# One-core attention and ternary layer: the last block's softmax sums as columns, out-projection per head

## The diff under test

It concerns the last pair. For its last block (block 3) the probabilities are added up on VectorE and GpSimd only to its 14th unit (j = 13); the totals so far and the last two units go to TensorE as weights against a column of ones, so that the sums of 128 queries come out as one column for each head and each of the four tiles of queries. The separate sum event, the turning, the spreading and the division of o are gone for this block. The copied, undivided o is projected with Wo per head (64 rows each) into four half banks, and VectorE adds each head's product of a tile, times the reciprocal column, to x. The transposed sum of the other pairs (yT) is turned and added to x earlier, at step 34. Of the order, the quantised turns of blocks 1 and 2 go to steps 35 and 42, the measuring of block 2 goes ahead of block 1's clip, block 3's measuring goes to step 43, and the bias of block 2 is added behind it, at step 45.

```diff
...
 
 
 LAST_EVENTS = {
-    27: ("qturn", 0, 0), 28: ("prod", 0, 0), 34: ("qturn", 0, 1), 36: ("prod", 0, 1), 46: ("qturn", 0, 2),
-    48: ("prod", 0, 2), 49: ("qturn", 0, 3), 50: ("prod", 0, 3),
+    27: ("qturn", 0, 0), 28: ("prod", 0, 0), 34: ("xturn", 0, 3), 35: ("qturn", 0, 1), 36: ("prod", 0, 1),
+    41: ("heads", 0, 3), 42: ("qturn", 0, 2), 48: ("prod", 0, 2), 49: ("qturn", 0, 3),
+    50: ("prod", 0, 3),
 }
+
+LAST_ADDED = PER_BLOCK * BLOCKS - 3
 
 
 LAST_ROOTS = {18: (0,), 26: (1,), 34: (2,), 45: (3,)}
 LAST_WORK = {
     16: ("measure", 0), 19: ("invert", 0), 21: ("measure", 1), 22: ("round", 0), 24: ("clip", 0), 27: ("invert", 1),
-    29: ("round", 1), 31: ("clip", 1), 32: ("measure", 2), 35: ("invert", 2), 37: ("round", 2), 39: ("clip", 2),
-    45: ("measure", 3), 46: ("invert", 3), 47: ("round", 3), 48: ("clip", 3),
+    29: ("round", 1), 31: ("measure", 2), 32: ("clip", 1), 35: ("invert", 2), 37: ("round", 2), 39: ("clip", 2),
+    43: ("measure", 3), 45: ("bias", 2), 46: ("invert", 3), 47: ("round", 3), 48: ("clip", 3),
 }
 LAST_HELP = {
     20: ("normalise", 0), 23: ("probe", 0), 28: ("normalise", 1), 30: ("probe", 1), 36: ("normalise", 2),
     38: ("probe", 2), 46: ("normalise", 3), 47: ("probe", 3),
 }
 PER_PAIR = {"k": BLOCKS, "q": BLOCKS, "v": TILES // 4, "shift": BLOCKS, "sum": BLOCKS, "out": BLOCKS,
-            "qturn": 0, "prod": 0}
+            "qturn": 0, "prod": 0, "xturn": 0, "sums": 0, "heads": 0}
+AT_THE_END = ("qturn", "prod", "heads")
 EVENT_KINDS = tuple(PER_PAIR)
 
 
...
     if u in table:
         kind, rel, arg = table[u]
 
-        if (now + rel).exists and not (kind == "v" and (now + rel).parity):
+        of = now + rel
+        at_the_end = of.is_last and arg == BLOCKS - 1 and kind in ("sum", "out")
+        if of.exists and not (kind == "v" and of.parity) and not at_the_end:
             return [(kind, now + rel, arg)]
     if pair.is_last and s in LAST_EVENTS:
         kind, rel, arg = LAST_EVENTS[s]
...
                 wait(eng, acc_shared, shared_count(pair, b, ACC_POOL[b]))
             wait(eng, acc_pool, pair.count(ACC_POOL_PAIR, ACC_POOL0[b] + ACC_POOL[b]))
 
+        def head_banks():
+
+            return ((st_ps[1][:, 0, :], A, (0, 1)), (st_ps[1][:, 1, :], B, (0, 1)), (st_ps[0][:, 1, :], A, (2, 3)),
+                    (o_ps, B, (2, 3)))
+
+        def added_up(pair, u):
+
+            b, j = UNIT[u]
+            return j > 0 and not (pair.is_last and b == BLOCKS - 1 and j > LAST_ADDED)
+
+        def acc_ready_to(eng, pair, j):
+
+            wait(eng, acc_shared, shared_count(pair, BLOCKS - 1, j))
+            wait(eng, acc_pool, pair.count(ACC_POOL_PAIR, ACC_POOL0[BLOCKS - 1] + j))
+
         def wait_probs(eng, pair, u):
 
             b, j = UNIT[u]
...
 
             for t in range(s - 1, s - 1 - UNITS, -1):
                 got = events_at(pair, t) if t >= 0 else events_at(pair + -1, t + UNITS)
-                if got and got[0][0] not in ("qturn", "prod"):
+                if got and got[0][0] not in AT_THE_END:
                     return got[0]
 
         def before_prev(n):
...
         def last_bank(kind, arg):
 
             if kind == "out":
-                return o_ps if arg == BLOCKS - 1 else misc
+                return misc
             return max_ps[("qturn", "prod").index(kind)]
 
         def spare(e):
...
 
             def event(kind, pair, arg, before):
 
+                if kind == "heads":
+                    pe.wait_ge(o_copied, BLOCKS * PAIRS)
+                    pe.wait_ge(probs_done, UNITS * PAIRS)
+                    for to, h, rs in head_banks():
+                        rows = slice(HEAD * h, HEAD * (h + 1))
+                        for r in rs:
+                            at = slice(P * r, P * (r + 1))
+                            mm = pe.matmul(to[:, at], o_raw[rows, at], wo_sb[pair.parity][rows, :], start=True,
+                                           stop=True, skip_group_check=True)
+                        mm.then_inc(filled["heads"], 1)
+                    return
                 if kind in ("qturn", "prod"):
 
                     pe.wait_ge(max_taken, PAIRS * ITEMS)
                     wait(pe, drained[kind], arg or None)
                     if kind == "prod":
                         pe.wait_ge(drained["qturn"], arg + 1)
-                elif before and not (kind == "out" and pair.is_last and arg == BLOCKS - 1):
+                elif before:
                     event_gone(pe, *before)
                 if kind in ("k", "q"):
                     project(kind, pair, arg)
...
 
                     pe.wait_ge(drained["out"], BLOCKS * (PAIRS - 2) + arg + 1)
                     to = last_bank(kind, arg)
-                    if arg == BLOCKS - 1:
-                        pe.wait_ge(o_copied, BLOCKS * PAIRS)
                     for r in range(PER_BLOCK):
                         at = slice(P * r, P * (r + 1))
                         pe.matmul(to[:, at], yT[:, BLOCK * arg:BLOCK * (arg + 1)][:, at], ident[:, :],
...
                         wait(pe, wo_in[pair.parity], wo_loads(pair))
                     pe.matmul(misc[:, :], wo_sb[pair.parity][:, :], o_norm[:, :], start=True, stop=True
                               ).then_inc(filled["out"], 1)
+                elif kind == "xturn":
+                    pe.wait_ge(drained["out"], BLOCKS * (PAIRS - 1))
+                    for r in range(PER_BLOCK):
+                        at = slice(P * r, P * (r + 1))
+                        mm = pe.transpose(misc[:, at], yT[:, BLOCK * arg:BLOCK * (arg + 1)][:, at], ident[:, :])
+                    mm.then_inc(filled["xturn"], 1)
                 elif kind == "qturn":
                     pe.wait_ge(quant_done, arg + 1)
                     for r in range(PER_BLOCK):
...
                                    probs[u % RING][:, h, c0:BLOCK], start=(j == 0), stop=last,
                                    skip_group_check=True)
                 mm.then_inc(values_done, 1)
+
+            def end_sums(pair, part):
+
+                first, b = UNIT0[BLOCKS - 1], BLOCKS - 1
+                if part == 0:
+                    acc_ready_to(pe, pair, LAST_ADDED)
+                    pe.wait_ge(probs_done, UNITS * PAIRS - 1)
+                    for r in range(PER_BLOCK):
+                        for h in (A, B):
+                            pe.matmul(st_ps[0][:, 0, PER_BLOCK * h + r:PER_BLOCK * h + r + 1],
+                                      acc[b % 2][:, h, P * r:P * (r + 1)], ones[:, 0:1], start=(r == 0 and h == A),
+                                      stop=False, skip_group_check=True)
+                j = LAST_ADDED + 1 + part
+                wait_probs(pe, pair, first + j)
+                for r in range(j - PER_BLOCK * b, PER_BLOCK):
+                    for h in (A, B):
+                        mm = pe.matmul(st_ps[0][:, 0, PER_BLOCK * h + r:PER_BLOCK * h + r + 1],
+                                       probs[(first + j) % RING][:, h, P * r:P * (r + 1)], ones[:, 0:1], start=False,
+                                       stop=(part == 1), skip_group_check=True)
+                if part == 1:
+                    mm.then_inc(filled["sums"], 1)
 
             pe.wait_ge(consts, 1)
             for n, e in enumerate(BEFORE):
...
                         of, v = unit_before(now, u, ago)
                         if of.exists and (now.exists or u == 0):
                             values(of, v)
+                            if of.is_last and v >= UNITS - 2:
+                                end_sums(of, v - (UNITS - 2))
                 for kind, of, arg in events_at(pair, s):
                     event(kind, of, arg, prev_event(pair, s))
 
...
                                                  op0=ALU.add, op1=ALU.add).then_inc(drained["out"], 1)
                     else:
                         dve.tensor_tensor(yT[:, at], misc[:, :], yT[:, at], ALU.add).then_inc(drained["out"], 1)
+                elif kind == "xturn":
+                    ts = slice(PER_BLOCK * arg, PER_BLOCK * (arg + 1))
+                    dve.wait_ge(filled["xturn"], 1)
+                    dve.tensor_tensor(x_sb[:, ts, :], misc.rearrange("p (t d) -> p t d", d=DIM), x_sb[:, ts, :], ALU.add
+                                      ).then_inc(drained["xturn"], 1)
+                elif kind == "heads":
+                    dve.wait_ge(filled["sums"], 1)
+                    link(dve.reciprocal(rec[:, 0:2 * PER_BLOCK], st_ps[0][:, 0, 0:2 * PER_BLOCK]))
+                    dve.wait_ge(drained["xturn"], 1)
+                    for n, (bank_of, h, rs) in enumerate(head_banks()):
+                        dve.wait_ge(filled["heads"], n + 1)
+                        for r in rs:
+                            x_t = x_sb[:, PER_BLOCK * arg + r, :]
+                            ins = dve.scalar_tensor_tensor(out=x_t, in0=bank_of[:, P * r:P * (r + 1)],
+                                                           scalar=rec[:, PER_BLOCK * h + r:PER_BLOCK * h + r + 1],
```

(15 more changed lines are left out.)

## The computation

```python
h = layernorm(x)
q, k, v = h @ Wq, h @ Wk, h @ Wv            # 16 heads of 64
logits = q @ k.T / 8 + causal mask          # per head, 2048 x 2048
o = softmax(logits) @ v                     # per head
x = x + concat(o) @ Wo + bo
y = layernorm(x)
y = clip(round(y / scale), -127, 127) * scale
out = x + y @ (ternary_weight - 1).T + bias
```

## The kernel as it stood

| what | us |
|---|---|
| time, median of 3 runs (lowest to highest) | 894.7 (894.62 to 894.81) |
| time of the profiled execution | 896.31 |
| span of the profiled execution | 894.6 |
| TensorE matmul busy in the span | 847.4 (95%) |
| VectorE busy in the span | 750.0 (84%) |
| GpSimd busy in the span | 499.5 (56%) |
| ScalarE busy in the span | 421.7 (47%) |
| mean of a 128x128 VectorE operation of the row maxima (line 926) | 0.279 |

### Its profile

One profiled execution on the slowest core, in us unless ns is written; L12 is line 12 of the kernel. 1 busy time (PEld: TensorE's weight loads), 2 busy tenths in 40 slices (PEclk: granted clock), 3 DMA queues, 4 the chain that ended last, 5 costly groups with the idle time before them and its releaser, 6 DMA issues.

```text
span 894.6 us, 12867 instructions
## 1 busy us (share of the span) xinstructions
PE 847.4 (95%) x3929; PEld 502.7 (56%) x3929; DVE 750.0 (84%) x1759; ACT 421.7 (47%) x624; POOL 499.5 (56%) x474
## 2 busy tenths in 40 slices
PE   4898989999999999999999999999999999999975
PEld 3555555556566555556565555656656555555533
DVE  7777988888987988889887889879888898868885
ACT  4544443455445444445544544454544544345661
POOL 5755536654567356655367545665466544675660
PEclk9999999999999999999999999999999999999995
DMA  3211120101102120111101011011101012010000
GB/s 87 47 25 27 25 83 1 45 13 25 24 13 51 24 72 2 29 28 25 25 13 39 13 48 48 12 46 25 25 1 39 13 24 72 13 25 1 12 12 23
DMA packets 20228, 26.25 MB, mean 29 GB/s; under 512 B 3264, under 2 KB 11456, under 8 KB 19648
## 3 DMA queue, kind: packets, MB, share of 16 engines
q1 hardware_dynamic: 20160, 25.44, 11.1%
HBM read 3.28 MB, written 1.05 MB: 5 GB/s over the span
## 4 chain that ended last, share of the span: by engine, by line
PE 69%; DVE 17%; issue 6%; POOL 4%; ACT 4%; DMA 0%; DVEq 0%; ACTq 0%; POOLq 0%
PE o_ps L680 19%; PE max L643 14%; PE st L662 11%; PE st L659 11%; DVE part_max L920 4%; PE misc L617 3%; POOL acc L1214 3%; ACT probs L804 2%; PE misc L592 2%; DVE acc L947 1%; PE misc L567 1%; PE misc L554 1%; DVE acc L951 1%; DVE recip L895 1%; DVE misc L903 1%
## 5 line engine op out<-in xcount | busy, mean ns | idle before, releaser
L1214 POOL TENSOR_TENSOR acc<-acc,probs 128x512 f32<-128x512 f32 (+5 forms) x256 | 339.4, 1326 | 209.1 <-ACT probs L804 194.4
L804 ACT ACTIVATE probs<-st 128x1024 f32<-128x1024 f32 (+1 forms) x320 | 281.1, 896 | 352.6 <-PE st L662 351.0
L920 DVE TENSOR_REDUCE part_max<-max 128x1 f32<-128x512 f32 x384 | 254.3, 683 | 42.8 <-PE max L643 38.5
L680 PE MATMUL o_ps<-probs,v 128*64 128x512 f32 (+3 forms) x1280 | 271.4, 542 | 4.3 <-POOL probs L1189 2.1
L951 DVE TENSOR_TENSOR acc<-acc,probs 128x512 f32<-128x512 f32 (+1 forms) x192 | 161.5, 841 | 2.4 <-POOL probs L1189 1.2
L680 PEld LDWEIGHTS o_ps<-probs,v 128*64 128x64 f32 x1280 | 76.5, 135 | 131.9 <-issue 87.6
L1210 POOL TENSOR_TENSOR acc<-probs 128x512 f32<-128x512 f32 (+2 forms) x32 | 54.5, 1704 | 93.4 <-ACT probs L804 93.4
L1189 POOL TENSOR_SCALAR_AFFINE_SELECT probs<-probs 128x256 f32<-128x256 f32 x128 | 61.8, 483 | 52.2 <-ACT probs L804 51.8
L925 DVE TENSOR_REDUCE part_max<-max 128x1 f32<-128x256 f32 (+1 forms) x188 | 76.5, 407 | 9.2 <-PE max L643 8.5
L926 DVE CUSTOM_DVE_ANT_0 junk<-max,mask_qk 128x128 f32<-128x128 f32 x252 | 70.4, 279 | 5.3 <-PE max L643 4.3
L659 PE MATMUL st<-qx_1a,kx_1a 128*128 128x512 f32 (+2 forms) x160 | 60.2, 376 | 0.0
(11 more groups left out here) (199 smaller groups left out, 1345.0 us busy)
## 6 DMA issues: line engine op xcount, KB each, us to landing
v<-xn SPq DMA_DIRECT2D x4, 1024.0 KB, 5.7
kx_0a<-kx_0a SPq DMA_DIRECT2D x16, 128.0 KB, 2.3
kx_0b<-kx_0b SPq DMA_DIRECT2D x16, 128.0 KB, 2.3
kx_1a<-kx_1a SPq DMA_DIRECT2D x16, 128.0 KB, 2.3
kx_1b<-kx_1b SPq DMA_DIRECT2D x16, 128.0 KB, 2.3
x_sb<-in_L_attn_x SPq DMA_DIRECT2D x4, 256.0 KB, 3.3
qy_0a<-qx_0a SPq DMA_DIRECT2D x8, 128.0 KB
qy_0b<-qx_0b SPq DMA_DIRECT2D x8, 128.0 KB
```

Of the source, the lines that this page charges most:

```text
L680: mm = pe.matmul(o_ps[HEAD * h:HEAD * (h + 1), c0:BLOCK], v_sb[pair.parity][:, j, HEAD * h:HEAD * (h + 1)], probs[u % RING][:, h, c0:BLOCK ...
L804: act.activation(probs[u % RING][:, :, c0:BLOCK], st_ps[u % 2][:, :, c0:BLOCK], ACT.Exp, scale=SCALE).then_inc(probs_done, 1)
L920: dve.tensor_reduce(part_max[:, b, row, ch:ch + 1], logits[:, :], AX.X, ALU.max).then_inc(max_taken, 1)
L1214: pool.tensor_tensor(to[:, :, c0:BLOCK], to[:, :, c0:BLOCK], probs[u % RING][:, heads, c0:BLOCK], ALU.add).then_inc(acc_pool, 1)
```

## Timing with the edit

Run time stayed within half a per cent, up by 0.16%.

The changed kernel took 897.12 us (median of 20 runs, 894.15 to 899.17); the kernel before took 895.4 us in 20 runs beside them. The ratio is 1.0016, with a 95% interval of 1.0009 to 1.0023: the change made the kernel 1.4 us slower (0.0016 of 895.4). The profiled execution took 897.73 us, with a span of 896.0 us beside 894.6 before.

The account below looks back on a forecast made before the run. A serial tail bounds the end: last units, then VectorE and TensorE by turns. x complete 3.9 to 5.7 us sooner, 0.8 given back, 0.6 gained earlier: 3.7 to 5.5 us faster, so 890.3 us, between 888.6 and 892.7.

Parts of the forecast that it names:

- The measuring ahead of the clip takes most of ScalarE's wait.: Last units: early block 2 measuring removes most of ScalarE's 1.45 us variance wait; less 0.69 for the turned sum, 0.6 gained.
- 28 weight loads, at 0.12 us each.: End of kernel: fourteen column matmuls for block 3's sums are 28 loads on TensorE, 3.4 us in all.
- the strongest way to be slower: End: clock falls before the column loads, 28 at 0.26 us, heads at low clock: about 895.8; slower by over 0.2%: 0.05.
- another mishap: Last units: the reordered units also lose 1.2 us, which with the fallen clock ends the kernel at 897.0 us.
- The heads: End: eight matmuls take twice 1.16 us at full clock or twice 2.07 at low; VectorE's additions end some 0.6 behind.
- The bias of block 2 between the measuring and the inversion: End: block 2's bias, 0.69 us, between block 3's measuring and inversion, beside ScalarE's later table load: 0.8 us given back.
- Reckoned were 867.5: End: the column sums start near 867.5 us and, with last values of 0.44 us between, stand at about 871.3.

## Afterwards

### Why the prediction was wrong

The prediction was 890.3 us, 4.4 us faster than the kernel before; the kernel became 1.4 us slower, at 897.12 beside 895.4. It got the mechanism of the end partly right and the effect of the new order the wrong way round.

**The main cause.** The change puts the measuring of block 2 ahead of the clip of block 1 on VectorE. With these two put back, and everything else of the change kept, the kernel took 893.24 us, 0.9973 of the kernel before: this one swap costs 3.9 us and turns a gain of 2.4 us (0.0027 of 895.33) into a loss. What it does is seen in the lengths of two stretches of the traces (us; columns are the matmuls with a column of ones that now make the softmax sums; the landmark is the start of the two exponentials ahead of ScalarE's table load, at 853.40 us before the change and at 853.27 after it):

| kernel | landmark to first column | columns and last values | landmark to x complete |
|---|---|---|---|
| before the change | none | none | 26.62 |
| before the change, with the swap alone | none | none | 27.34 |
| changed | 16.65 | 6.84 | 27.33 |
| changed, old order of measuring and clip | 15.02 | 4.26 | 23.11 |
| changed, inversion two steps earlier | 14.64 | 4.14 | 22.62 |
| changed, two useless matmuls in the idle time | 16.19 | 5.26 | 25.29 |

Of the 4.22 us by which the old order brings x forward in the traces, 1.63 come from an earlier start of the columns and 2.58 from faster columns.

**"The measuring ahead of the clip takes most of ScalarE's wait."** This step, counted as 0.6 us gained with the turned sum already taken off, failed. The 1.45 us wait for the variance did go, but the root that it makes possible has to be inverted by VectorE before ScalarE can normalise with it, and that inversion came later, not earlier: the root started at 856.54 us, the inversion at 863.18, which is 9.91 us after the landmark, where it is 7.16 with the old order put back. The clip's place was not the difference, since it stands ahead of the inversion in both orders. VectorE runs the same list of operations up to the inversion in both, without a wait, but with the swap the list takes 13.56 us (849.62 to 863.18) against 10.80. Six of its operations took 1.46 to 1.70 us and ran beside additions on GpSimd, with the old order three (1.41 to 1.66); other operations of the same kinds took 0.42 to 0.76, the clip's first one 1.50 in the one trace and 0.42 in the other. With the wait for the variance gone, two of GpSimd's additions (at 859.25 and 861.44) come ahead of the inversion that with the old order come behind its start. That these additions stretch VectorE's operations is read from the traces; no run takes them away. ScalarE waited 3.32 us for the result of the inversion, with the exponential of unit 37 behind the normalisation in its queue (unit 37 is the third from last of the pair). The Trainium skill's page "TensorE: Matmul & The Clock Gate", section "Part 1: The HAM clock gate", states that ScalarE's queue is strictly first in, first out. This trace agrees: the scores of unit 37 were done by 863.5, and their exponential began at 865.74. The operation that the turned sum adds to VectorE at step 34 was not the main cause: with it kept and the order put back, the wait was 0.53 us, and with the swap in the kernel before, which lacks it, 2.84.

**"28 weight loads, at 0.12 us each."** This term was mis-sized, and is the larger part of the loss. The count was right; the loads took 0.23 us each, because the clock had fallen from 2.4 to 1.2 GHz before the first of them. TensorE had been idle for 2.13 us, waiting for the late exponential. With that idle time filled by two matmuls whose product nobody reads, and the wait of ScalarE left at 3.32 us, the first sixteen loads took 1.99 instead of 3.58 us, and the kernel 894.78 us. With thirteen of the fourteen column matmuls left out it took 891.27: the loads stand on the path one by one, ahead of the last values and the copy of o. The prediction named this end as the strongest way to be slower: 895.8 us with the clock fallen before the columns (the terms that it states add up to 895.5), 897.0 if the reordered units lost 1.2 us as well. That this lies so near 897.12 is in part luck, since its load of 0.26 us measured 0.23 and its heads of 4.14 us took 2.23. It gave slower by over 0.2% a chance of 0.05, and within 0.2%, where the result lies, 0.08. It laid the fall of the clock to the column loads, counted as idle, and the late units to another mishap; it didn't see that the new order itself would empty TensorE, ahead of the loads, and so make both.

**Two prices of one swap.** In the kernel before the change the swapped order alone cost 1.3 us (ratio 1.0014, 1.0003 to 1.0025). There the sums are streamed past the weights only after VectorE's last additions, and the clock stood at 0.50 when they began, with the swap (871 to 873 us) and without it (872 to 873); only the later start is paid. In the changed kernel the same stall costs 3.9 us, because weight loads follow it.

**What held.** The heads (the eight projections of o with Wo, one per head and tile) and the additions to x took 3.84 us from the last column to x complete; the prediction had 3.0 at the full clock and 4.8 at the low one. At the low clock, where they ran, two misses nearly cancel: the heads took 2.23 us instead of 4.14, and VectorE's additions ended 1.67 us behind TensorE instead of 0.6. The bias of block 2 between the measuring and the inversion cost 0.66 us (from x complete to the inversion 2.44 us, before 1.78); the prediction had 0.8 for it and the table load together. With the order put right the new end does gain, but 2.4 us and not 4.4: TensorE has the columns behind the values of unit 38 (its matmuls with v), so that they start 15.02 us after the landmark, which is 868.4 in the time of the profile before and the moment at which these values end there too. Reckoned were 867.5, the end of VectorE's addition, less the 0.6 to be gained earlier: the start was 1.5 us too early.

The run-to-run spread of the changed kernel (894.15 to 899.17) is wider than that of the kernel before (894.32 to 897.02). That the moment at which the clock falls makes the difference would fit, since the fastest run also had the highest mean granted clock (0.985), but of these runs only one has a trace, and it stays open.

### What to carry to other kernels

An operation that is moved earlier brings nothing until the last link behind it moves too: here the measuring went ahead, the inversion kept its place and came even later, and an engine that works in order held its main work for it. Before work is turned into many weight loads with little to stream, look at what TensorE does in the microseconds ahead of it: such work takes twice as long at the lower clock, and a wait on quite another engine can bring the clock down. A stall is to be priced together with what follows it: the same swap cost 1.3 us in one kernel and 3.9 in the other.

### What was not expected of the hardware

One-column matmuls filled TensorE's records, and the clock fell or stayed down all the same. In the changed kernel its records fill 2.00 of 2.00 us in each of 869 to 871, 871 to 873 and 873 to 875, and 3.00 of 3.00 in 875 to 878, where the heads follow, and the granted clock stays at 0.50. With the old order put back the records fill 2.00 of 2.00 us in 867 to 869, at the full clock, and the clock falls within 869 to 871 (mean 0.63), during the columns. The Trainium skill's page "TensorE: Matmul & The Clock Gate", section "Part 1: The HAM clock gate", says that the clock is set by how busy the engine has been. The rows of the changed kernel differ from it as far as full records in the profile are taken for a busy engine. Whether one-column work is the reason isn't shown. The fall with the old order could also be a late answer to the idle time ahead of the columns (0.92 us at 864.20). In the kernel before, matmuls of 512 columns filled 2.00 of 2.00 us in 873 to 875 at 0.50 too. And with the two added matmuls the clock came back, after the last columns and the heads, to a mean of 0.69 in 877 to 879 and 1.00 in 879 to 881.

The eight matmuls of the heads, with 64 rows each, took 2.23 us at the lower clock (876.70 to 878.93), where twice the 2.07 us of four matmuls with 128 rows had been reckoned: those of the two heads overlap in the trace, where for instance a record of head B runs from 878.09 to 878.51 and one of head A starts at 878.13.
